# Group normalisation and attention on eight cores: the input normalised by column halves, and image 1's statistics moved ahead of the loop

### Which function is being tuned?

```python
xg = xf.reshape(b, N_GROUPS, -1)                       # xf: b, 512, 1024; 32 groups
mean = xg.mean(axis=-1, keepdims=True)
var = xg.var(axis=-1, keepdims=True)
xn = ((xg - mean) * jax.lax.rsqrt(var + EPS)).reshape(b, c, t)
xn = xn * gn_w[:, None] + gn_b[:, None]
qkv = jnp.einsum('oc,bct->bot', qkv_w, xn) + qkv_b[:, None]
qkv = qkv.reshape(b * N_HEADS, 3 * c // N_HEADS, t)    # 8 heads of 64 channels
q, k, v = jnp.split(qkv, 3, axis=1)
weight = jnp.einsum('bct,bcs->bts', q * scale, k * scale)
weight = jax.nn.softmax(weight.astype(jnp.float32), axis=-1).astype(weight.dtype)
a = jnp.einsum('bts,bcs->bct', weight, v)
hh = jnp.einsum('oc,bct->bot', proj_w, a.reshape(b, c, t)) + proj_b[:, None]
return (xf + hh).reshape(b, c, h, w)
```

### What was edited?

Image 0 is still loaded in whole tiles, but it is normalised in eight column halves. The first four halves and the first half of the V weights come first, and the first V projections wait for these alone. The statistics of the input start when the first tile of x lands; the small vectors are loaded in two groups (scale and shift of the normalisation, and the biases), turned apart and read later. The moments of image 1 are taken in the head stage behind V projections, its mean, variance and inverse deviation at the end of the head stage, and its eight normalised halves are computed in steps 4 to 35 of the loop. In the loop ScalarE now takes the high part straight from x, ahead of VectorE, and VectorE's `tensor_scalar` there is a `scalar_tensor_tensor`. The bias is added to the first four residual tiles during the head stage, not at its end.

```diff
-VAR_STEP = 19
-RSQRT_STEPS = [20, 21, 22]
-SLOPE_STEP = 23
-NORM_STEPS = [25, 27, 29, 30, 32, 34, 35, 37]
+HI_STEPS = [4, 8, 11, 14, 18, 23, 26, 30]
+Y_STEPS = [6, 11, 13, 17, 21, 27, 29, 34]
+LO_STEPS = [8, 12, 15, 19, 23, 28, 31, 35]
...
+MOMENTS_AFTER = {V0[5]: (0, 1), V0[6]: (2, 3), V0[7]: (4, 5), QK00[0]: (6, 7)}
+MEAN_AFTER, VAR_AFTER = QK00[2], QK00[3]
+BIASED_AFTER = {V0[5]: 0, V0[6]: 1, V0[7]: 2, QK00[0]: 3}
 IN_TOPS, V_TOPS, W_TOPS = 0, 1, 2
 TOP_COLUMNS = (1, 2, 5)
-W_TOPS_AFTER = 5
+W_TOPS_AFTER = 6
+XN_PARTS_BEFORE = {("v", 0, 0, 0): 1, ("v", 0, 4, 0): 2, ("v", 1, 0, 0): 3, ("v", 1, 4, 0): 4, ("qk", 1, 0, 0): 4}
...
+        def part_of(k):
+            kc, half = k % KC, k // KC
+            return kc, slice(half * HALF, (half + 1) * HALF)
...
             w_rows = qkv_w.rearrange("(q a k r) c -> a k r q c", a=2, k=3, r=D)
-            for kind in (2, 1, 0):
+            at_v = wn_at(8)
+            for part, landed in ((0, w_loaded[2]), (1, v_rest_loaded)):
+                for a in range(2):
+                    sp.dma_start(wn[a * D:(a + 1) * D, at_v + 2 * part:at_v + 2 * part + 2, :],
+                                 w_rows[a, 2, :, 2 * part:2 * part + 2, :]).then_inc(landed, 16)
+            for kind in (1, 0):
                 for a in range(2):
                     at_m = wn_at(kind * 4)
...
-                sp.wait_ge(xn_done[kc], 1)
+                sp.wait_ge(xn_done[kc], 2)
                 sp.dma_start(xc[:, kc, :], xr_v[1, kc * P:(kc + 1) * P, :]).then_inc(xc_loaded[kc], 16)
...
                     kc, ps, pm = FILLER_MATMULS[n]
-                    if n % 3 == 0 and item in (("v", 0, 0, 0), ("v", 1, 0, 0), ("v", 1, 4, 0), ("qk", 1, 0, 0)):
-                        pe.wait_ge(xn_done[kc], 1 if b == 0 else 2 if item == ("v", 1, 0, 0) else 3)
+                    if n % 3 == 0 and item in XN_PARTS_BEFORE:
+                        pe.wait_ge(xn_done[kc], XN_PARTS_BEFORE[item])
...
-            pe.wait_ge(vecs_loaded, 6 * 16)
-            nc.tensor.transpose(VECS_TURNED, vec_rows[:], id32[0:24, 0:24]).then_inc(vecs_turned, 1)
+            pe.wait_ge(gn_loaded, 2 * 16)
+            nc.tensor.transpose(GN_TURNED, gn_rows[:], id32[0:8, 0:8]).then_inc(gn_turned, 1)
             tops_to_row(IN_TOPS)
             tops_to_all(IN_TOPS)
+            pe.wait_ge(biases_loaded, 4 * 16)
+            nc.tensor.transpose(BIASES_TURNED, bias_rows[:], id32[0:16, 0:16]).then_inc(biases_turned, 1)
             group_average(0, 0)
...
                     tops_to_all(W_TOPS)
+                if item == MEAN_AFTER:
+                    group_average(1, 0)
+                if item == VAR_AFTER:
+                    group_average(1, 1)
...
-                        pe.wait_ge(stat_read, 3 if i - 1 == MEAN_STEP else 4)
-                    if b == 0 and i in (MEAN_STEP, VAR_STEP):
-                        group_average(1, (i == VAR_STEP) * 1)
+                    if n == LAG:
+                        pe.wait_ge(stat_read, 4)
                     if n >= LAG:
                         weighted_sum(n - LAG)
...
-            def normalised_hi_from_x(kc):
+            def normalised_hi_from_x(k):
+                kc, cols = part_of(k)
                 act.wait_ge(norm_ready, 1)
-                nc.scalar.activation(XN[:, 0, HI, kc, :], xc[:, kc, :], ACT.Identity, bias=shift[:, kc:kc + 1],
+                nc.scalar.activation(XN[:, 0, HI, kc, cols], xc[:, kc, cols], ACT.Identity, bias=shift[:, kc:kc + 1],
                                      scale=slope[:, kc:kc + 1]).then_inc(xh_done, 1)
             def normalised_hi(k):
-                kc, half = k % KC, k // KC
-                cols = slice(half * HALF, (half + 1) * HALF)
-                act.wait_ge(xy_done, KC + k + 1)
-                nc.scalar.activation(XN[:, 1, HI, kc, cols], xc[:, kc, cols], ACT.Copy).then_inc(xh_done, 1)
+                kc, cols = part_of(k)
+                act.wait_ge(norm_ready, 2)
+                nc.scalar.activation(XN[:, 1, HI, kc, cols], xc[:, kc, cols], ACT.Identity, bias=shift[:, kc:kc + 1],
+                                     scale=slope[:, kc:kc + 1]).then_inc(xh_done, 1)
...
             w_sums(2)
-            for kc in range(KC):
-                normalised_hi_from_x(kc)
+            for k in range(KC):
+                normalised_hi_from_x(k)
             for F, item in enumerate(HEAD_FILLERS):
                 if item[0] == "w":
                     w_parts_hi(item, head_bank_of(F))
                 else:
                     filler_hi(item)
                 if F == 3:
+                    for k in range(KC, 2 * KC):
+                        normalised_hi_from_x(k)
                     w_sums(1)
+                if F == 4:
                     w_sums(0)
...
                         filler_hi(item)
-                    if b == 0 and i in NORM_STEPS:
-                        normalised_hi(NORM_STEPS.index(i))
+                    if b == 0 and i in HI_STEPS:
+                        normalised_hi(HI_STEPS.index(i))
             transposed_hi(IMAGES * STEPS - 1)
...
+                v.tensor_tensor(topd[0:n, 0:n], id32[0:n, 0:n], top1[0:n, 0:1].to_broadcast([n, n]), ALU.mult) \
+                    .then_inc(tops_spread, 1)
             def tops_taken(stage, to):
                 dve.wait_ge(tops_wide, stage + 1)
                 v.tensor_scalar(to, TOPS_WIDE[:, 0:TOP_COLUMNS[stage]], 1e-30, None, ALU.max).then_inc(tops_read, 1)
                 dve.wait_ge(tops_read, stage + 1)
...
-            def normalised_from_x(kc):
+            def normalised_from_x(k):
+                kc, cols = part_of(k)
                 dve.wait_ge(norm_ready, 1)
-                v.tensor_scalar(head_y[kc], xc[:, kc, :], slope[:, kc:kc + 1], shift[:, kc:kc + 1],
+                v.tensor_scalar(head_y[kc][:, cols], xc[:, kc, cols], slope[:, kc:kc + 1], shift[:, kc:kc + 1],
                                 ALU.mult, ALU.add).then_inc(xy_done, 1)
+            def normalised_lo_from_x(k):
+                kc, cols = part_of(k)
+                dve.wait_ge(xh_done, k + 1)
+                dve.wait_ge(xy_done, k + 1)
+                v.tensor_tensor(XN[:, 0, LO, kc, cols], head_y[kc][:, cols], XN[:, 0, HI, kc, cols], ALU.subtract) \
+                    .then_inc(xn_done[kc], 1)
             def normalised(k):
-                kc, half = k % KC, k // KC
-                cols = slice(half * HALF, (half + 1) * HALF)
-                dve.wait_ge(norm_ready, 2)
-                v.tensor_scalar(xc[:, kc, cols], xc[:, kc, cols], slope[:, kc:kc + 1], shift[:, kc:kc + 1],
-                                ALU.mult, ALU.add).then_inc(xy_done, 1)
+                kc, cols = part_of(k)
+                dve.wait_ge(xh_done, 2 * KC + k + 1)
+                v.scalar_tensor_tensor(xc[:, kc, cols], xc[:, kc, cols], slope[:, kc:kc + 1],
+                                       shift[:, kc:kc + 1].to_broadcast([P, HALF]), ALU.mult, ALU.add) \
+                    .then_inc(xy_done, 1)
             def filler_scaled(item, bank=FB[:]):
...
-            vecs_taken()
-            in_tops_ready()
             for kc in range(KC):
                 for half in range(2):
                     half_moments(0, kc, half)
                 channel_moments(kc)
                 if kc == 0:
+                    gn_taken()
+                    in_tops_ready()
+                if kc == 1:
                     tops_of_all_rows(IN_TOPS)
-                if kc == 1:
-                    in_scales()
+            in_tops_taken()
             group_mean(0)
+            in_scales()
             group_variance(0)
+            biases_taken()
             inverse_std()
             slopes()
             normalised_from_x(0)
@@ -1058,15 +1111,16 @@
             normalised_from_x(1)
             tops_of_all_rows(V_TOPS)
             normalised_from_x(2)
+            normalised_from_x(3)
             v_scales()
-            normalised_from_x(3)
+            normalised_lo_from_x(3)
             for F, item in enumerate(HEAD_FILLERS):
                 if item == ("v", 0, 0, 0):
-                    dve.wait_ge(xh_done, KC)
-                    dve.wait_ge(xy_done, KC)
-                    v.tensor_tensor(XN[:, 0, LO, 3, :], head_y[3], XN[:, 0, HI, 3, :], ALU.subtract) \
-                        .then_inc(xn_done[3], 1)
+                    for k in range(KC, 2 * KC):
+                        normalised_from_x(k)
                     v_result_scales()
+                if item == ("v", 0, 1, 0):
+                    normalised_lo_from_x(KC + 3)
                 if item[0] == "w":
                     w_parts_lo(item, head_bank_of(F))
                 else:
@@ -1079,6 +1133,14 @@
                 if F == W_TOPS_AFTER + 1:
                     w_scales()
                     qk_result_scales()
+                for k in MOMENTS_AFTER.get(item, ()):
+                    half_moments(1, k // 2, k % 2)
+                    if k % 2:
+                        channel_moments(k // 2)
+                if item == MEAN_AFTER:
```

(137 more changed lines are left out.)

### What does the profiler show before the change?

One profiled execution on the slowest core, in us unless ns is written; L12 is line 12 of the kernel. 1 busy time (PEld: TensorE's weight loads), 2 busy tenths in 40 slices (PEclk: granted clock), 3 DMA queues, 4 the chain that ended last, 5 costly groups with the idle time before them and its releaser, 6 DMA issues.

```text
span 484.6 us, 12779 instructions; the slowest of 8 cores (479.8 to 484.6 us)
## 1 busy us (share of the span) xinstructions
PE 429.3 (89%) x5010; PEld 252.0 (52%) x5010; DVE 349.7 (72%) x688; ACT 364.5 (75%) x543; POOL 329.1 (68%) x294
## 2 busy tenths in 40 slices
PE   0339999889899878799999999999999999998985
PEld 0213653355556444456556566666565665564652
DVE  0795646888887777778776788788777777777622
ACT  1282435989788877899998899999999888887800
POOL 1062336767689888788887788788887759576821
PEclk9978999999999999999999999999999999999999
DMA  8965000887768667598888887989988999999973
GB/s 212 224 179 167 1 1 0 143 147 138 132 133 128 113 99 122 97 142 139 147 111 153 122 141 134 161 133 146 132 150 137 140 155 207 207 215 169 222 191 120
DMA packets 208742, 67.94 MB, mean 140 GB/s; under 512 B 201504, under 2 KB 201516, under 8 KB 208684
## 3 DMA queue, kind: packets, MB, share of 16 engines
q1 hardware_dynamic: 208624, 67.13, 77.8%
q10 hardware_dynamic: 60, 0.01, 0.0%
HBM read 12.60 MB, written 4.19 MB: 35 GB/s over the span
## 4 chain that ended last, share of the span: by engine, by line
PE 57%; DVE 15%; ACT 8%; DMA 7%; issue 6%; POOL 4%; SPq 1%; ACTq 1%; POOLq 0%; DVEq 0%
PE FB L504 20%; PE AV L586 12%; PE SC L536 12%; PE TO L563 6%; ACT Pr L707 5%; DMA out_dram<-xres 3%; POOL PHL L1180 3%; PE TO L504 3%; DVE nmax L1017 2%; DMA vec_rows<-in_L_conv_proj_b_dram 2%; DVE xc L983 2%; DVE halves L927 2%; DMA xres<-in_x_dram 2%; ACT PTE L724 2%; PE TO L596 2%
## 5 line engine op out<-in xcount | busy, mean ns | idle before, releaser
L1180 POOL TENSOR_TENSOR PHL<-Pr,PHL 128x768 f16<-128x768 f32 x128 | 210.4, 1647 | 62.2 <-ACT PHL L718 61.3
L707 ACT ACTIVATE Pr<-SC,nbias,sscale 128x1024 f32<-128x1024 f32 (+1 forms) x154 | 160.3, 1058 | 32.7 <-DVE nbias L1018 29.5
L1017 DVE TENSOR_REDUCE nmax<-SC 128x1 f32<-128x1024 f32 x102 | 124.5, 1221 | 38.1 <-PE SC L536 36.4
L718 ACT ACTIVATE PHL<-Pr 128x768 f16<-128x768 f32 x128 | 107.9, 843 | 4.1
L536 PE MATMUL SC<-QK 64*128 64x512 f16 x768 | 105.6, 379 | 2.8 <-ACT Pr L707 2.7
L586 PEld LDWEIGHTS AV<-V,PTD 128*128 128x128 f16 x2304 | 86.8, 98 | 33.1 <-DVE on L1038 3.5
L586 PE MATMUL AV<-V,PTD 128*128 128x65 f16 (+1 forms) x2304 | 90.6, 193 | 3.4 <-DVE on L1038 2.6
L504 PE MATMUL FB<-XN,Wqkv 128*128 128x512 f16 x360 | 91.0, 379 | 1.0 <-DVE yf L1006 1.0
L1030 DVE TENSOR_TENSOR PTE<-TO,PTE 128x256 f16<-128x256 f32 x128 | 53.7, 419 | 32.2 <-ACT PTE L724 30.6
L563 PE MATMUL TO<-id,Pr 128*128 128x128 f32 x256 | 53.8, 292 | 8.7 <-DVE PTE L1030 4.3
L563 PEld LDWEIGHTS TO<-id,Pr 128*128 128x128 f32 x256 | 27.1, 141 | 50.1 <-issue 39.5
(11 more groups left out here) (131 smaller groups left out, 427.9 us busy)
## 6 DMA issues: line engine op xcount, KB each, us to landing
xc<-in_x_dram SPq DMA_DIRECT2D x8, 512.0 KB, 4.9
xres<-in_x_dram SPq DMA_DIRECT2D x16, 256.0 KB, 3.5
out_dram<-xres SPq DMA_DIRECT2D x16, 256.0 KB, 3.7
QK<-in_L_conv_qkv_w_dram SPq DMA_DIRECT2D x6, 512.0 KB, 15.7
PTD<-PHL SPq DMA_TRANSPOSE x128, 3.9
PTD<-in_L_conv_proj_w_dram SPq DMA_DIRECT2D x1, 1024.0 KB, 20.4
vec_rows<-in_L_conv_qkv_b_dram ACTq DMA_DIRECT2D x3, 2.0 KB
vec_rows<-in_L_conv_gn_w_dram ACTq DMA_DIRECT2D x1, 2.0 KB
```

The costliest lines, as they stand in the source:

```text
L707: ins = nc.scalar.activation(Pr[:, n % 2, cols], banks, ACT.Exp, bias=nbias[:, n % 4:n % 4 + 1], scale=sscale[:, 0:1])
L718: nc.scalar.activation(PHL[:, n % NPHL, HI], Pr[:, n % 2, 0:DC], ACT.Copy).then_inc(ph_done, 1)
L1017: chain(v.tensor_reduce(nmax[:, q:q + 1], scores_of(n)[0][1], AX.X, ALU.max, negate=True))
L1180: v.tensor_tensor(PHL[:, n % NPHL, LO], Pr[:, n % 2, 0:DC], PHL[:, n % NPHL, HI], ALU.subtract).then_inc(pl_done, 1)
```

### How long did it take before?

| what | value |
| --- | --- |
| time, median of 3 runs | 487.49 us (487.32 to 489.7) |
| the profiled execution: its time, span of its slowest core | 486.33 us, 484.6 us |
| spans of all eight cores | 479.8 to 484.6 us |
| PE busy in the span | 429.3 us (89%) |
| ACT, DVE, POOL busy in the span | 364.5 (75%), 349.7 (72%), 329.1 us (68%) |
| one `bn_stats` of 128x512 on DVE, median | 682 ns |
| DVE `xc` normalised in the loop, 128x512, shortest / median / longest of 8 | 537 / 1082 / 1814 ns |
| POOL low part of 128x512 in the loop, median | 1154 ns |
| image 0: last moments end, first normalisation starts | 20.4 us, 25.5 us |
| DMA rate in 0 to 35 us, in 44 to 78 us | 210 GB/s, 6 GB/s |

### What was predicted before the run?

Two stretches, in the head stage and the loop, were taken as not bound by PE, with PE the limit behind them. 9.5 - 1 + 5.5 + 1.5 - 0.5 = 15 us, so 487.5 becomes 472.5 us, range 467 to 480 us.

### Faster or slower?

Faster: a run takes 4.7% less time than it did.

The change made the kernel faster by more than was forecast. The ratio of its time to that of the kernel before is 0.9533, with a 95% interval of 0.9494 to 0.9571; from 487.66 us, the median of 17 runs of before, that is 464.9 us. The predicted range began at 467 us.

What follows compares the result with a forecast made beforehand.

Steps and rivals of the forecast that it cites:

- the statistics taken out: Early steps of the loop: fewer VectorE instructions there were to give 1.5 us.
- the hand-over of the normalisation: Last loop stretch: the new order removes ScalarE's 10.6 us wait for normalised x; with the slow form gone, 5.5 of 9.0 us.
- The start of the statistics and the halved first normalisation: Head stage: slopes 7 us earlier, halving another 2 to 3 us; first V projection 9.5 us earlier, less about 1 us.
- The slow form of the operation: Last loop stretch: the change removes VectorE's slow form, counted together with ScalarE's wait as 5.5 us of PE's 9.0 us idle.
- The cost of the early steps: Early steps of the loop: the normalisation moved there was to cost about 0.5 us of the 1.5 us gained.

### Why was the prediction right in the head stage and too small in the loop?

The prediction named 472.5 us, a gain of 15 us; the measured gain is 22.8 us, from 487.66 to 464.9 us. The direction and both places were right. The main cause of the outcome is that waits between the engines went from the first 40 steps of the loop, which became 13.3 us shorter, beside 8.5 us in the head stage. The forecast had 6.5 and 8.5 us for the two, so what failed is the size of the loop's terms: 1.5 us for the statistics taken out (5.8 us measured) and 5.5 us for the hand-over of the normalisation (7.3 to 8.7 us measured).

**The start of the statistics and the halved first normalisation: right.** The forecast had the first normalisation at 18.5 us and the first V projection at 25.5 us. Measured on a core of the changed kernel they start at 18.1 and 25.0 us, against 25.5 and 35.1 us before. By the median over the cores the first V projection came 9.2 us earlier, where 9.5 us were forecast. The first step of the loop begins at 71.9 us, against 80.4 us (medians over cores at full clock). With the head stage changed for image 0 alone it began at 71.0 us, so moving image 1's statistics there costs about 0.9 us, less than the 2.8 us by which the cores of one kernel can differ there; the forecast allowed 1 us. The pieces of the first normalisation took 0.53 us and not the 0.4 us of the forecast.

**The statistics taken out of the loop: right in sign, four times too small.** The forecast put 1.5 us on it. With the statistics in the head stage and the normalisation left exactly as before, steps 0 to 23 took 61.8 us instead of 67.5 us. VectorE was busy for 57.6 us of those 67.5 us and took the row maximum of the next step behind each piece of the statistics; ScalarE's exponential waited 8.5 us for VectorE's result, and 2.3 us without the statistics. The forecast read PE's idle time of the early stretches and gave no working for its share of it. The wait that prices the term is the exponential's: it fell by 6.2 us, and the stretch by 5.8 us. All of the statistics went at once, VectorE's moments with PE's averages and GpSimd's deviation, so the share of each is not shown.

**The hand-over of the normalisation: right in kind, too small, and half of its reason wrong.** The forecast counted 5.5 us of 9.0 us of idle PE. ScalarE's eight waits for the normalised x added up to 10.6 us, and most of that was on the path. With the statistics out of the loop and the old order and form kept, VectorE's instruction was put two steps ahead of ScalarE's, and GpSimd's one step behind it: steps 24 to 39 went from 58.0 to 49.3 us. So what paid need not be that ScalarE reads x itself. It was enough that no engine meets, in one step, an instruction whose input another engine is only then to make. In an order of work that is fixed, such a wait holds back all that stands behind it: in the kernel without the gap ScalarE waited 11.1 us for `xc`, and VectorE in turn 11.5 us for `PTE`, the high part that ScalarE copies from the transposed numerators; with the gap the first was gone and the second 3.8 us.

**The slow form of the operation: wrong.** The forecast took VectorE's `tensor_scalar`, 0.54 to 1.81 us for one size, as a cost that the new form removes. With the old form put back in the changed kernel the 40 steps took 111.6 us instead of 112.5 us. The rows of `xc` in the changed kernel and in that one, with the shortest, median and longest duration, show why:

```profile
L1033 DVE SCALAR_TENSOR_TENSOR xc<-xc,slope,shift x8: 792/1256/1624, 89.8 to 170.0; 128x512 f32<-128x512 f32 x8
```

```profile
L1033 DVE TENSOR_SCALAR xc<-xc,slope,shift x8: 534/992/1399, 91.2 to 170.4; 128x512 f32<-128x512 f32 x8
```

The new form is slower at its best (0.79 against 0.53 us) and its longest is as far above its shortest (0.83 against 0.87 us).

**The cost of the early steps: wrong as a cost.** The forecast took off 0.5 us for normalising from step 4 on. Packed again into steps 23 to 38, the changed kernel took 112.4 us for the 40 steps, spread it took 112.5 us. Spreading makes steps 0 to 23 longer by 3.0 us and steps 24 to 39 shorter by 2.8 us, and gains nothing.

The loop's sum on the runs is then 125.8 us before; 119.7 us without the statistics (6.1 us less); 112.4 us with the new hand-over as well (7.3 us less, in the new form; 8.7 us in the old one with a gap); 112.5 us spread. The 1.0 us that the sum of 8.5 and 13.3 us leaves of 22.8 us is within the interval of the ratio (1.9 us to either side) and was not traced further; steps 40 to 111 took 205.7 us in both kernels.

### What carries over to other kernels?

Where several engines run a fixed order of work, price a producer and its consumer that sit in the same step by the consumer's wait, and not by a share of the idle time of the engine that bounds the kernel. Here about three quarters of the wait came back as time: 8.7 us of 11.1 us with the normalisation packed, 6.3 us of 8.5 us with it spread. Moving the producer two steps ahead removed the wait here, and costs no new instruction. When work is taken off an engine, look up who waits for that engine in the very stretch; and try order, form and placement apart, since here the gap paid 6 to 9 us, the placement nothing, and the form cost 0.9 us.

### What did the runs show of the hardware?

One VectorE instruction of 128x512 in float32 took 0.53 us or over 1.3 us, depending on when it ran. In the head stage of the changed kernel GpSimd waits until all four halves are normalised, and there the durations hardly vary:

```profile
L1019 DVE TENSOR_SCALAR Pr<-xc,slope,shift x4: 532/534/545, 18.1 to 25.3; 128x512 f32<-128x512 f32 x4
L1019 DVE TENSOR_SCALAR AT<-xc,slope,shift x4: 527/531/535, 19.5 to 26.3; 128x512 f32<-128x512 f32 x4
```

In the kernel before, GpSimd's subtractions ran from 26.9 us on. The two instructions of 128x1024 that began ahead of them took 0.8 us, and so did the third, which began at 29.1 us, less than 0.1 us before one subtraction gave way to the next. The last began at 30.4 us, in the middle of one, and took 2.04 us:

```profile
L976 DVE TENSOR_SCALAR Pr<-xc,slope,shift x2: 802/807/812, 25.5 to 26.4; 128x1024 f32<-128x1024 f32 x2
L976 DVE TENSOR_SCALAR AT<-xc,slope,shift x2: 795/1420/2045, 29.1 to 30.4; 128x1024 f32<-128x1024 f32 x2
```

The Trainium skill, page "SBUF — State Buffer", section "Who interferes with whom", says that VectorE and GpSimd share a pair of ports, that `tensor_scalar` in its two-port mode locks it, and that an instruction of VectorE with two inputs in SBUF also contends with one of GpSimd that reads SBUF. By that rule the new form, whose shift is a second input in SBUF, is no way out, and the traces agree: 0.79 to 1.62 us in the loop, where GpSimd is busy for most of the time. The traces say when each ends. In the changed kernel all eight began while a GpSimd instruction ran, and all ended 0.54 or 0.55 us after that one's end; with the old form put back, 0.28 or 0.29 us after it. One of each, with the GpSimd instruction that it met (start, us), first the changed kernel:

```profile
148.13 1.64 POOL L1234 TENSOR_TENSOR PHL<-Pr,PHL 128x768 f16<-128x768 f32 x1 [0.45 <-ACT PHL L747]
148.70 1.62 DVE L1033 SCALAR_TENSOR_TENSOR xc<-xc,slope,shift 128x512 f32<-128x512 f32 x1
```

```profile
148.78 1.65 POOL L1233 TENSOR_TENSOR PHL<-Pr,PHL 128x768 f16<-128x768 f32 x1 [0.45 <-ACT PHL L747]
149.35 1.36 DVE L1033 TENSOR_SCALAR xc<-xc,slope,shift 128x512 f32<-128x512 f32 x1
```

So both forms stand until the GpSimd instruction is done, and the new one then takes 0.26 us more; over eight that is 2.1 us of VectorE, an estimate from these figures, and the 40 steps were 0.9 us longer with it.

What I had not expected is that this stretching mattered so little: with durations of 0.56 to 1.86 us in the kernel with the old form and the gap, steps 24 to 39 still took 49.3 us.
